# A graph network kernel: 13 superblocks of rows summed inside the scatter stage

**Profile.** How to read it: one execution, slowest core, us unless ns; L and a number is a source line. 1 busy time by engine, 2 the same in 40 slices (tenths; PEclk the granted TensorE clock), 3 DMA queues, 4 the chain that set the end, 5 groups by cost and what they waited for, 6 DMA issues and landing times. The chain is left out here.

```text
span 1663.0 us, 32277 instructions
## 1 busy us (share of the span) xinstructions
PE 1382.6 (83%) x9699; PEld 1077.4 (65%) x9700; DVE 924.3 (56%) x3106; ACT 561.8 (34%) x1522; POOL 707.7 (43%) x759
## 2 busy tenths in 40 slices
PE   6788888888878878799968998937888779888887
PEld 3445555555545545598856997537887778787876
DVE  6555656566555656587678545514444444444444
ACT  7433434343333434594023110412222222222222
POOL 4656656656556566420000000534544445455540
PEclk8878777777877788899998999869888898888888
DMA  7643223322222222268870000646455555555630
GB/s 211 204 130 89 82 82 106 97 90 80 79 83 79 83 87 81 72 159 235 252 92 1 2 2 1 189 125 161 132 143 147 136 137 143 130 151 148 163 100 23
DMA packets 249750, 187.41 MB, mean 113 GB/s; under 512 B 44681, under 2 KB 226432, under 8 KB 249440
## 3 DMA queue, kind: packets, MB, share of 16 engines
q1 hardware_dynamic: 214650, 135.70, 30.8%
q0 software_dynamic: 22656, 46.87, 9.6%
q10 hardware_dynamic: 12264, 2.70, 0.8%
HBM read 139.64 MB, written 43.62 MB: 110 GB/s over the span
## 5 line engine op out<-in xcount | busy, mean ns | idle before, releaser
L2441 POOL DMA_INDIRECT between<-p_table,src_g x292 | 285.4, 977 | 584.1 <-DMA p_table<-n_nm 304.3
L879 POOL DMA_INDIRECT rows_by_block<-h_t,mean_bc x312 | 301.3, 966 | 209.8 <-issue 87.4
L432 PE MATMUL acc<-ones_b 128*128 128x512 bf16 x815 | 274.5, 458 | 42.1 <-issue 17.9
L977 DVE TENSOR_TENSOR between<-between,acc 128x600 f32 x208 | 161.3, 775 | 105.8 <-remote 58.5
L2583 ACT ACTIVATE between<-acc 128x384 f32<-128x384 f32 (+2 forms) x156 | 72.6, 465 | 431.4 <-remote 179.7
L1056 PE MATMUL acc<-n_nm 128*128 128x384 bf16 (+1 forms) x832 | 179.3, 349 | 15.0 <-issue 11.0
L1056 PEld LDWEIGHTS acc<-n_nm 128*128 128x128 bf16 x832 | 87.4, 113 | 102.8 <-issue 64.9
L911 ACT ACTIVATE bases<-acc 1x26 f32<-1x26 f32 x103 | 18.8, 182 | 390.4 <-DVE agg_sum L955 301.0
L2688 PE MATMUL acc<-w_msg,between 128*128 128x128 f32 x584 | 141.0, 324 | 11.0 <-issue 10.9
L432 PEld LDWEIGHTS acc<-ones_b 128*128 128x128 bf16 x815 | 71.2, 106 | 111.0 <-issue 85.8
L1400 PE MATMUL acc<-n_nm,h_t 128*128 128x128 f32 (+1 forms) x946 | 137.1, 304 | 7.1 <-DVE n_nm L1300 6.9
(11 more groups left out here) (271 smaller groups left out, 2858.8 us busy)
## 6 DMA issues: line engine op xcount, KB each, us to landing
h_t<-in_edge_attr SPq DMA_DIRECT2D x78, 256.0 KB
h_t<-rows_by_block SPq DMA_DIRECT2D x71, 260.0 KB
between<-in_edge_attr SPq DMA_DIRECT2D x36, 512.0 KB
h_t<-rows_by_block SPq DMA_DIRECT2D x57, 195.0 KB
between<-in_dst SPq DMA_DIRECT2D x36, 288.0 KB
n_nm<-rows_by_block SPq DMA_DIRECT2D x69, 130.0 KB
by_dst<-q_whole_table SPq DMA_DIRECT2D x138, 64.0 KB
agg_sum<-in_edge_attr SPq DMA_DIRECT2D x25, 256.0 KB
```

What stands on the lines that cost most here:

```text
L432: pe.matmul(acc[:, bank * BANK:(bank + 1) * BANK].rearrange("p (a n) -> p a n", n=P), ones_b[:, :], ones_b[:, :].rearrange("p (a n) -> p a ...
L879: pool.indirect_dma_start(rows_by_block, bass.IndirectOffsetOnAxis(ap=place_in_table[:, t:t + 1], axis=0), row_group(g)[:, j, :], None).th ...
L977: dve.tensor_tensor(between[:, :, bass.ds(first, W)], between[:, :, bass.ds(first, W)], acc[:, o:o + NB * WS].rearrange("p (b w) -> p b w" ...
L2441: pool.indirect_dma_start(got[:, q, j * D:(j + 1) * D], None, p_table, bass.IndirectOffsetOnAxis(ap=src_g[:, n * G + j:n * G + j + 1], axi ...
```

**Old kernel.**

| what | value |
|---|---|
| device time, median of 3 (lowest, highest) | 1352.6 us (1350.38, 1352.72) |
| span of the profiled execution | 1663.0 us |
| PE busy | 1382.6 us, 83% |
| DVE busy | 924.3 us, 56% |
| ACT busy | 561.8 us, 34% |
| POOL busy | 707.7 us, 43% |
| stretch 400 to 440 us (scatter stage): PE, DVE, ACT, POOL busy | 34.12, 21.66, 13.80, 22.16 us of 40 |
| the same stretch: granted clock, GB/s | 0.83, 84 |
| stretch 800 to 840 us (`sum_blocks`): PE, DVE, ACT, POOL busy | 36.43, 28.61, 1.56, 0.00 us of 40 |
| the same stretch: granted clock, GB/s | 1.00, 249 |

**Task.**

```python
row, col = (edge_index[0], edge_index[1])
edge_aggr = jnp.zeros((x.shape[0], edge_attr.shape[1]), dtype=x.dtype)
edge_aggr = edge_aggr.at[row].add(edge_attr).at[col].add(edge_attr)
node_features = jnp.concatenate([x, edge_aggr], axis=1)
```

**Change tried.** Reads of the 13 superblocks (39 reads of up to 4 tiles) move into `place_and_count`, from group 40 to group 93. ACT makes their one-hots (absolute difference to a row of node numbers, then ReLU of one minus that), PE sums them into one bank of PSUM that had held the warm-up products, and ACT copies the sum of each superblock to `held`. The row space is the space of `x_nm`, whose load moves from group 48 to group 100. Between pairs 85 and 201 the warm-up products write the last 128 columns of the second bank of each pair, so there are four times as many of a quarter of the width, and they stand behind the count products of the pair. `sum_blocks` keeps only the 25 blocks (98 reads), and its first reads wait for the whole scatter stage.

```diff
+            early_reads = reads_of_superblocks()
+            read_at_group = {EARLY_READ + r * 7 // 5: r for r in range(len(early_reads))}
...
+            first_sum, after_sums = EARLY_READ * PG + 5, (max(read_at_group) + 8) * PG
...
+                    def early_read(r):
+                        u, row, k, is_first, is_last = early_reads[r]
+                        if r == 0:
+                            sp.wait_ge(tail_zero.h, tail_zero.at(16 * TAILS))
+                        if r >= EB_IN:
+                            sp.wait_ge(nodes_summed.h, nodes_summed.at(r + 1 - EB_IN))
+                            sp.wait_ge(kept.h, kept.at(r + 1 - EB_IN))
+                        sp.dma_start(early_rows[:, r % EB_IN, 0:k, :], rows_by_block[row * P:(row + k) * P, :].rearrange("(j p) w -> p j w", p=P))\
+                          .then_inc(block_in[r % EB_IN].h, 16)
...
-                        if g == 6 * ROWG:
+                        if g in read_at_group:
+                            early_read(read_at_group[g])
+                        if g == GROUPS - 4:
                             sp.wait_ge(vec.h, vec.at(1))
+                            sp.wait_ge(nodes_summed.h, nodes_summed.at(len(early_reads)))
+                            sp.wait_ge(kept.h, kept.at(len(early_reads)))
...
                     sp.wait_ge(loaded.h, loaded.at(16 * 23))
+                    sp.wait_ge(pair_done.h, pair_done.at(PAIRS))
+                    for q in range(ROWG):
+                        sp.wait_ge(scattered[q].h, scattered[q].at(SC * GROUPS // ROWG))
                     for r, (u, row, k, is_first, is_last) in enumerate(reads_by_source()[0:LB_IN]):
-                        sp.wait_ge(pair_done.h, pair_done.at((GROUPS - ROWG + r + 1) * PG))
-                        sp.wait_ge(scattered[r].h, scattered[r].at(SC * GROUPS // ROWG))
                         load_by_source(sp, r, row, k)
...
+                    def keep_keys(r):
+                        u, row, k = early_reads[r][0:3]
+                        act.wait_ge(block_in[r % EB_IN].h, block_in[r % EB_IN].at(16 * (r // EB_IN + 1)))
+                        if r >= EB_HOT:
+                            act.wait_ge(nodes_summed.h, nodes_summed.at(r + 1 - EB_HOT))
+                        for j in range(k):
+                            last = act.activation(early_hots_of(r)[:, j, :], iota_w[:, 0:SBN], ACT.Abs, scale=-1.0, bias=early_rows[:, r % EB_IN, j, D:D + 1])
+                        last.then_inc(early_away.h, 1)
+                        act.activation(k2[:, row:row + k, :], early_rows[:, r % EB_IN, 0:k, D:KW], ACT.Copy).then_inc(kept.h, 1)
+                        act.wait_ge(early_away.h, early_away.at(r + 1))
+                        act.activation(early_hots_of(r), early_hots_of(r), ACT.Relu, scale=-1.0, bias=ones[:, 0:1]).then_inc(nodes_hot.h, 1)
+
+                    def take_sum(u):
+                        act.wait_ge(nodes_summed.h, nodes_summed.at(last_early[u] + 1))
+                        act.activation(held[:, u * SBN:(u + 1) * SBN], acc[:, EARLY_AT:EARLY_AT + SBN], ACT.Copy).then_inc(agg_read.h, 1)
...
                     for i in range(PAIRS):
                         lows(i)
+                        r = early_of_pair(i - 3)
+                        if r is not None:
+                            keep_keys(r)
+                        r = early_of_pair(i - 6)
+                        if r is not None and early_reads[r][4]:
+                            take_sum(early_reads[r][0])
...
+                    def early_sum(r):
+                        u, row, k, is_first, is_last = early_reads[r]
+                        pe.wait_ge(nodes_hot.h, nodes_hot.at(r + 1))
+                        if is_first and u >= 1:
+                            pe.wait_ge(agg_read.h, agg_read.at(u))
+                        for j in range(k):
+                            last = pe.matmul(acc[:, EARLY_AT:EARLY_AT + SBN], early_rows[:, r % EB_IN, j, 0:D], early_hots_of(r)[:, j, :],
+                                             start=is_first and j == 0, stop=is_last and j == k - 1)
+                        last.then_inc(nodes_summed.h, 1)
...
-                        stream_ones(pe, IDLE_BANK, WARM_UP if i % WARM_EVERY == WARM_EVERY - 1 else WARM_PAIR)
+                        r = early_of_pair(i - 5)
+                        if r is not None:
+                            early_sum(r)
+                        warm = WARM_UP if i % WARM_EVERY == WARM_EVERY - 1 else WARM_PAIR
+                        if not first_sum <= i < after_sums:
+                            stream_ones(pe, IDLE_BANK, warm)
...
+                        if first_sum <= i < after_sums:
+                            stream_ones(pe, at_bank(i) // BANK + 1, 4 * warm, 3 * P)
...
-                        if r == here + 40:
+                        if r == 82:
                             dve.wait_ge(checked.h, checked.at(NB))
```

More of the change, by code:

```diff
@@ L96 @@
 LB_IN = 6
-LB_HOT = 3
+LB_HOT = 4
+EB_IN = 2
+EB_HOT = 2
+EARLY_READ = 40
 SUM_BANKS = 7
@@ L315, in build @@
         b1_row = sb("b1_row", [P, H2])
-        tab_row = sb("tab_row", [1, 2, 2, ST * P], I32)
-        tab_bc = sb("tab_bc", [P, 2, 2, ST * P])
-        shifts = [sb(f"shift{k}", [P, SLOTS_OF[k], GS[k]]) for k in range(2)]
+        held = sb("held", [P, NSB * SBN])
         win_f = sb("win_f", [1, PAIRS])
@@ L343, in build @@
         bounds = bounds_space.take([1, 4, NB])
+        keys_space = Space(mean_bc[:, 2500:NP], F32)
+        rel_pos = keys_space.take([P, TILES_HERE])
+        rel_good = keys_space.take([P, TILES_HERE])
+        k2 = keys_space.take([P, TILES_HERE, 2])
+        first2 = keys_space.take([1, TILES_HERE])
         late_grid = Space(mean_bc[:, 2 * EC:NP], F32)
@@ L353, in build @@
         src_i = space.take([P, SLOTS * G], I32)
+        held_space = Space(held[:, :], F32)
+        tab_row = held_space.take([1, 4 * ST * P], I32).rearrange("p (a b s) -> p a b s", a=2, b=2)
+        tab_bc = held_space.take([P, 4 * ST * P]).rearrange("p (a b s) -> p a b s", a=2, b=2)
+        shifts = [held_space.take([P, SLOTS_OF[k], GS[k]]) for k in range(2)]
         slot_space = Space(space.flat[:, space.used:NB * NP], U8)
@@ L402, in build @@
         key2 = more_space.take([P, TILES2])
+        early_sum_space = Space(x_nm[:, :, :].rearrange("p b f -> p (b f)"), F32)
+        early_rows = early_sum_space.take([P, EB_IN, LR, KW])
+        early_hots = early_sum_space.take([P, EB_HOT, LR * SBN])
         odd = sb("odd", [P, 6])
@@ L427, in build, with stream_ones @@
         idx_read = signal("idx_read")
-        def stream_ones(pe, bank, times):
+        def stream_ones(pe, bank, times, skip=0):
             for _ in range(times):
-                pe.matmul(acc[:, bank * BANK:(bank + 1) * BANK].rearrange("p (a n) -> p a n", n=P), ones_b[:, :],
-                          ones_b[:, :].rearrange("p (a n) -> p a n", a=1).broadcast_to([P, BANK // P, P]), start=True, stop=True)
+                pe.matmul(acc[:, bank * BANK + skip:(bank + 1) * BANK].rearrange("p (a n) -> p a n", n=P), ones_b[:, :],
+                          ones_b[:, :].rearrange("p (a n) -> p a n", a=1).broadcast_to([P, (BANK - skip) // P, P]), start=True, stop=True)
         def bank_pair(i):
@@ L722, in build @@
         taken = signal("taken")
+        nodes_hot = signal("nodes_hot")
+        nodes_summed = signal("nodes_summed")
+        agg_read = signal("agg_read")
+        kept = signal("kept")
+        early_away = of_block = signal("of_block")
         SC = 16 * KC
@@ L789, in scatter_rows, with reads_of_superblocks @@
                 rows_got[RING - ROWB + q].passed(rounds * SC)
-        def reads_by_source():
+        def reads_of_superblocks():
             reads = []
@@ L796, in reads_by_source @@
                     reads.append((s, base2(s) + j, min(LR, cap2(s) - j), j == 0, j + LR >= cap2(s)))
+            return reads
+        def reads_by_source():
+            reads = []
             for b in range(NB):
@@ L800, in reads_by_source @@
                 for k in ((3, 3) if n == 6 else (4, 3, 3, 3) if n == 13 else (4, 4, 3, 3)):
-                    reads.append((NSB + b, base1(b) + at, k, at == 0, at + k == n))
+                    reads.append((b, base1(b) + at, k, at == 0, at + k == n))
                     at += k
@@ L806, in load_by_source @@
             q = r % LB_IN
-            sp.dma_start(rows_in_block[:, q, 0:k, :], rows_by_block[row * P:(row + k) * P, :].rearrange("(j p) w -> p j w", p=P)).then_inc(block_in[q].h, 16)
+            sp.dma_start(rows_in_block[:, q, 0:k, :], rows_by_block[row * P:(row + k) * P, :].rearrange("(p j) w -> p j w", j=k)).then_inc(block_in[q].h, 16)
         def place_and_count():
@@ L822, in place_and_count @@
             RANKS = KC * NK
+            EARLY_AT = IDLE_BANK * BANK
             EARLY_FROM = SURE2[1] // KC
@@ L825, in place_and_count, with early_hots_of, early_of_pair @@
             TAILS = 4
+            early_reads = reads_of_superblocks()
```

(53 more changed lines are left out.)

8 lines of the change are left out of this document (3 added, 5 removed).

**Outcome.** Change in run time: -3.7%.

| | median | runs | lowest, highest |
|---|---|---|---|
| kernel before | 1351.82 us | 4 | 1350.38, 1352.72 |
| changed kernel | 1300.53 us | 4 | 1292.79, 1305.17 |

The ratio is 0.9625, with a 95% interval from 0.9585 to 0.9666: the change makes the kernel 51.3 us faster. On another chip, beside four more runs of the changed kernel (median 1295.16 us), the ratio was 0.9581 [0.9539, 0.9623].

The account below looks back on a forecast made before the run. It took TensorE to pace the scatter stage: about 100 us of added TensorE work, less 35 us absorbed and 50 us gained in the sums, makes +15 us. It expected 1368 us, 8 times in 10 between 1318 and 1410 us.

Parts of the forecast that it names:

- The gain: Stage of the sums: 276 instructions at 0.191 us removed, 53 us, less 3 us taken back; about 50 us saved.
- a check on ACT: Integrity check, 24 x 2.96 us = 71 us, beside a stage of about 90 us; DVE waits at read 82, 3 us lost.
- TensorE is also the engine that the rest waits for: Scatter stage: TensorE holds up the other engines, so superblock work moved there adds TensorE work, together about 100 us.
- added TensorE work: Scatter stage, some 115 of 208 pairs: 53 us of products plus 46 us for changed warm-up products, about 100 us.
- 35 us of it absorbed: Scatter stage: TensorE's idle 0.5 us per pair, or a better granted clock, absorbs perhaps 50 us; 35 us booked.
- The term for the split warm-up products: Scatter stage: 12 products of 128 columns for 3 of 512 cost 0.4 us more per pair, 46 us in all.
- The sum products themselves: Scatter stage: the moved superblock products cost TensorE the same 53 us there, more where the clock is low.
- The other side that was named: Scatter stage: added products fill latency waits and lift the clock; stage grows only 20 us, kernel 1322 us; faster overall 0.39.
- ACT's added work: Scatter stage: 138 absolute differences and 39 Relus, 85 us, mostly fit into ACT's 183.8 us idle in 300 us.

**Why the prediction was wrong.**

It forecast 1368 us, 8 times in 10 between 1318 and 1410 us, with a chance of 0.55 for slower and 0.39 for faster. The kernel went from 1351.8 to 1300.5 us.

**The main cause of the outcome.** A piece of about 55 us, the reading and summing of the 13 superblocks, left the stage behind the scatter stage, where nothing else covered it, and ran inside the scatter stage, whose length another engine sets. GpSimd issues the 416 indirect DMAs of the scatter stage one per 1.265 us (0.96 us each and 0.30 us between two), 526 us in all; with a few longer ones it was 533.4 us from the first to the last before the change and 532.7 us after it. So nothing was paid for the added work, and the last product of the sums ended 51.2 us earlier (704.0 to 652.8 us). The whole kernel became 51.3 us faster.

**The gain was sized rightly.** 276 products' weight loads at 0.191 us make 53 us; with 3 us for a check on ACT that now runs beside a shorter stage, the prediction booked 50 us. From the end of the last indirect DMA to the last sum product it was 151.4 us before and 101.9 us after, 49.5 us less. The 3 us for the check were not measured by themselves.

**The step that failed: "TensorE is also the engine that the rest waits for" in the scatter stage.** From it came the cost: some 100 us of added TensorE work over 115 of the 208 pairs of tiles, 35 us of it absorbed, 65 us paid. In fact none was paid: GpSimd sets the pace of that stage, and the stage kept its 533 us. That was shown from both sides. With TensorE's warm-up products (products of ones whose results are not used) doubled in 117 pairs of the kernel before, TensorE was busy for 298.8 of 300 us and the time was 1.0016 of before, interval 0.9993 to 1.0040. With three small dependent copies on GpSimd in each of the 104 groups of the kernel before, its last indirect DMA came 127 us later and the kernel took 1476.2 us in place of 1352.0 us.

**What misled it.** The trace that it read had a span of 1663.0 us for a kernel of 1352 us. In it GpSimd waited up to 4.8 us at a time for ACT, the clock in the scatter stage was about 0.78, and TensorE was idle for "issue". A second trace of the same kernel, with a span of 1344.9 us, has none of these waits of GpSimd (the longest is 0.3 us), and its clock from 200 to 500 us is 0.94. The indirect DMAs took 671 us from the first to the last in the long trace and 533 us in the second: 138 of the 318 us between the two spans lie there. What held up the first traced execution stays open. The number that was sound in both traces is the 0.96 + 0.30 us of an indirect DMA: 416 of them make 526 us. Beside 310 us of unexplained span, that bound for the stage should have been set before TensorE's share of busy time was believed. The share hid TensorE's room, too. The Trainium skill, "Perfetto Trace Analysis", section "Identifying the Most-Contended Engine", says that the busy share of matmuls is no good measure of how near TensorE is to its roofline, and that the busy share of weight loads (with the achieved FLOP rate) is to be taken. The traces agree: before the change matmuls were busy for 260 us and weight loads for 162 us from 200 to 500 us, and there was room for the sums; afterwards it was 291 and 256 us.

**The term for the split warm-up products.** 12 products of 128 columns for 3 of 512 were booked at 0.4 us per pair, 46 us in all, from small rank products of 0.10 us each. Twelve of them took 0.83 us, where three had taken 0.81 us: 0.02 us per pair, 2 us in all. With wide ones put back, 261 of them were busy for 69.0 us in 200 us of the stage, and 1004 narrow ones for 68.3 us. The kernel then took 1294.1 us, a ratio to before of 0.9581 (0.9552 to 0.9610), beside 0.9625 and 0.9581 of the changed kernel in two comparisons; but this time could not have shown a price on an engine that does not set the pace. The sum products themselves were booked at 53 us and were busy for 67.4 us from 200 to 500 us (272 of the 276).

**The other side that was named had the direction, and half of the reason.** It was put as 1322 us, by filled waits and a better clock, with the stage 20 us longer. The work did fall into time that TensorE had free, but the stage did not grow at all, which is nearly all of the 21 us between 1322 and 1300.5 us, and its length did not hang on the clock: with no warm-up products at all in those pairs the clock fell to 0.83, the last indirect DMA started at 551.6 us, and the kernel took 1300.1 us.

**ACT's added work did fit, as booked, but ACT as such was not what mattered.** It was booked at 85 us; ACT was busy for 145 us before and 233 us after from 200 to 500 us. With the one-hots made by DVE in one comparison of two SBUF tensors per read the kernel took 1310.9 us, a ratio of 0.9709 (0.9684 to 0.9734); an indirect DMA that began during such a comparison lasted up to 1.71 us instead of 0.96, and the last one started 11.3 us later. Made by DVE with one tensor and a scalar per partition, it took 1294.3 us, like the changed kernel beside it (1295.2 us). What counts in that stage is to leave GpSimd undisturbed.

**Not shown.** The kernel was not run with less than 416 indirect DMAs, so how long the stage would be with GpSimd out of the way is open. Which engine would come next is open too: TensorE was busy for 291 of 300 us with the early sums, but 96 us of that were warm-up products, and 299 us had cost nothing.

**What to carry to other kernels.**

Before asking what added work costs in a stage, find the engine whose operations follow one another at a fixed distance from the stage's first to its last, and multiply count by distance: here 416 x 1.265 us = 526 us, of a stage of 533 us. Work on the other engines was then free while it left that chain alone. Work on the pacing engine costs what does not fit into its gaps, and so does an operation of a neighbour that holds it up. When the span of a trace is far from the timed runs, its waits and its clock may belong to that execution alone, as here; the counts, and durations that stay the same all through the trace, as the 0.96 us of an indirect DMA, did carry over.

**What the runs showed of the hardware that was not expected.**

- An indirect DMA from 128 partitions kept GpSimd for 0.96 us and the next began 0.30 us after its end; a small GpSimd copy of 0.20 us put between two of them cost only 0.07 us of the chain (7.8 us in 104 groups), three dependent ones about 1.2 us (127 us in 104 groups).
- A DVE comparison of two SBUF tensors (1.14 us) stretched an indirect DMA that began 0.27 us into it from 0.96 to 1.71 us, and 19 of 21 that began during one ended 0.83 or 0.84 us after it; a DMA that had run for 0.46 us or more was not stretched; four comparisons with one tensor and a scalar per partition (1.31 us together) left it at 0.96 us.
- Splitting bf16 products of 512 columns into four times as many of 128, each with its own weight load, changed 0.81 us into 0.83 us.
- Two traced executions of one kernel had spans of 1663.0 and 1344.9 us, while its timed runs lay between 1344.5 and 1356.5 us.
